# TensorE's step words in a relational GNN pass, loaded in mid-round instead of at the round's start

**Profile.** The page is one execution under the profiler, slowest core; times in us unless marked ns, Lnnn a source line. Parts: engine busy times, 40 slices in busy tenths (PEclk is TensorE's granted clock), DMA queues, the critical chain, the costliest instruction groups (busy, mean ns, idle before and its releaser), DMA issues. The chain is left out here.

```text
span 15584.2 us, 234541 instructions
## 1 busy us (share of the span) xinstructions
PE 9888.0 (63%) x59600; PEld 8866.2 (57%) x59600; DVE 7693.5 (49%) x17406; ACT 1836.2 (12%) x4779; POOL 8975.1 (58%) x9487
## 2 busy tenths in 40 slices
PE   3666666666666666666666666655666666666666
PEld 3555566666666555555555555554555555555555
DVE  4444344444444444434555555553555555555556
ACT  1000000000000000000000000003333333333333
POOL 4666655555555466665555555536655565565565
PEclk7777777888787777777888878777878888888888
DMA  5554344444444333333444444435666666666666
GB/s 128 117 116 103 68 85 87 87 87 88 85 88 86 69 67 68 67 69 80 86 86 86 86 85 85 84 87 160 188 178 185 184 190 186 180 192 186 180 186 190
DMA packets 1349027, 1836.55 MB, mean 118 GB/s; under 512 B 281751, under 2 KB 913264, under 8 KB 1341525
## 3 DMA queue, kind: packets, MB, share of 16 engines
q1 hardware_dynamic: 814865, 881.15, 22.6%
q0 software_dynamic: 300000, 634.20, 20.4%
q10 hardware_dynamic: 232911, 306.19, 5.9%
HBM read 1361.75 MB, written 458.67 MB: 117 GB/s over the span
## 5 line engine op out<-in xcount | busy, mean ns | idle before, releaser
L280 POOL DMA_INDIRECT p_g<-htab,src_i x6250 | 5905.3, 945 | 4397.4 <-ACTq L689 2456.7
L902 PE MATMUL p_pg<-p_g,p_oh 128*120 x33600 | 5478.1, 325 | 2080.0 <-issue 1731.4
L902 PEld LDWEIGHTS p_pg<-p_g,p_oh 128*120 128x120 f32 x33600 | 5061.6, 228 | 2465.9 <-issue 2426.0
L1275 POOL DMA_INDIRECT a_g<-xlw,src_i x3125 | 2981.6, 954 | 2125.5 <-SPq L1314 1119.6
L833 DVE SCALAR_TENSOR_TENSOR p_acc<-p_acc,cont,p_pg 120x129 f32<-120x129 f32 x3360 | 1163.6, 346 | 4820.2 <-PE p_pg L902 1842.3
L774 DVE SCALAR_TENSOR_TENSOR p_oh<-key,qbase,p_cols 128x600 f32<-128x600 f32 x3370 | 2808.0, 833 | 109.7 <-issue 55.4
L1779 PE MATMUL a_pg<-a_v,a_into 128*128 128x132 f32 x7000 | 1170.1, 326 | 1256.9 <-DVE A L1699 886.1
L1374 ACT ACTIVATE a_away<-a_dst,a_minus 128x640 f32 x727 | 602.8, 829 | 11321.5 <-issue 11109.0
L1779 PEld LDWEIGHTS a_pg<-a_v,a_into 128*128 128x128 f32 x7000 | 1060.9, 232 | 1318.9 <-issue 1233.8
L863 PE MATMUL p_pt<-ident,p_s 120*128 120x120 f32 x2100 | 383.1, 325 | 1414.5 <-DVE p_st L812 571.2
L1699 DVE TENSOR_TENSOR A<-a_pg,A 128x132 f32 x700 | 203.2, 290 | 1931.0 <-DMA x_dram<-A 1627.1
(11 more groups left out here) (233 smaller groups left out, 6660.6 us busy)
## 6 DMA issues: line engine op xcount, KB each, us to landing
a_xj<-xjw ACTq DMA_DIRECT2D x725, 330.0 KB
xjw<-a_g SPq DMA_DIRECT2D x625, 330.0 KB
partial<-p_acc SPq DMA_DIRECT2D x3360, 60.5 KB
a_dst<-in_dst_dram SPq DMA_DIRECT2D x625, 320.0 KB
p_s<-partial SPq DMA_DIRECT2D x2100, 60.5 KB
p_g<-htab,src_i POOLq DMA_INDIRECT x6250
a_g<-xlw,src_i POOLq DMA_INDIRECT x3125
a_xr<-xrw ACTq DMA_DIRECT2D x728, 66.0 KB
```

The lines of the kernel that those rows point to most:

```text
L280: pool.indirect_dma_start(rows[:, (k * G + q) * W:(k * G + q + 1) * W], None, table, bass.IndirectOffsetOnAxis(ap=src_i[:, g * G + q:g * G ...
L902: last = t.matmul(pg[bank(c, k)], onehot[b][:, q * KW:(q + 1) * KW], gath[:, ds(to + q * W, W1)], start=(q == 0), stop=(q == G - 1))
L1275: pool.indirect_dma_start(gbuf[k][:, q * W:(q + 1) * W], None, xlw, bass.IndirectOffsetOnAxis(ap=src_i[:, (SLOTS * i + k) * G + q:(SLOTS * ...
```

**Starting point.**

- time, median of 3 runs: 12209.23 us (12207.31 to 12219.34)
- profiled execution: its span: 15584.2 us
- PE, PEld busy: 9888.0 us, 8866.2 us
- DVE busy: 7693.5 us
- POOL busy: 8975.1 us
- ACT busy: 1836.2 us
- mean granted TensorE clock: 0.788 of full speed

**Computes.**

```python
# N = 12500 nodes, E = 400000 edges sorted by dst, 128 features
h = relu(layernorm(x))
x = x + rgcn2(relu(rgcn1(h)))     # twice: for every node and each of 10 relations the
                                  # mean of h[src], then einsum('nrd,rdo->no') + h @ root + b
h = relu(layernorm(x))
x = x + gat(h)                    # per edge: leaky_relu(xl[src] + xr[dst]) . att, softmax
                                  # over the edges of dst, weighted sum of xl[src], + bias
```

**Modification.** The ten words of a round are no longer loaded at its start. The first round loads three; behind step 2 of each round (and behind what `mean` issues there, a tile's products) ten are loaded, for steps 3 to 9 of this round and 0 to 2 of the next. The number of loads of ten stays one per round.

```diff
+WORDS_AT = 2
...
                         def body(j, c, chunk, early, steps_on=True):
                             i = at_round(j, c)
                             peel = isinstance(i, int) and i == 0
-                            if steps_on:
-                                packed = load(pe, PE_, qgroup, UN * i, UN, PTOP)
+                            if steps_on and peel:
+                                words.extend(load(pe, PE_, qgroup, 0, WORDS_AT + 1, PTOP))
                             for k in range(UN):
                                 if steps_on:
                                     s, b = UN * i + k, k % QLOOK
-                                    gp1, to = count(packed[k]), within(packed[k] >> 10, (QSLOTS - 1) * G * W)
+                                    word = words.pop(0)
+                                    gp1, to = count(word), within(word >> 10, (QSLOTS - 1) * G * W)
                                     pe.wait_ge(s_oh, s + 1)
                                     pe.wait_ge(s_here, gp1)
...
                                 mean(j, c, k)
                                 then.pe(pe, j, c, k)
+                                if steps_on and k == WORDS_AT:
+                                    words.extend(load(pe, PE_, qgroup, UN * i + k + 1, UN, PTOP))
+                        words = []
                         then.pe_start(pe)
                         all_rounds(pe, first, body)
```

**After the run.** Run time stayed within half a per cent, up by 0.35%.

The changed kernel took 12255.12 us (median of five runs, 12250.25 to 12265.69) against 12207.31 us for the kernel before in the same set (12205.42 to 12219.34): ratio 1.0035, 95% interval 1.0024 to 1.0045. That is 53 us over the forecast of 12,202 us and 20 us above the top of its range.

What follows compares the result with a forecast made beforehand. Gathers were taken as the bound: 11.72 ms, 11.98 ms with the single waits at pass starts, some 0.23 ms left for prologue, tails and slot waits of 12.21 ms; less 5 to 10 us gained, 12,202 us, range 12,110 to 12,235 us.

Steps and rivals of the forecast that it cites:

- the gathers bound the kernel: Relational and attention passes: 9375 GpSimd gathers at 1.25 us fill 11.72 ms of the 12.21 ms measured without the profiler.
- the 2456.7 us of waits for free slots: Gathers' waits for freed slots in the profile: not in the timed run, mostly made by the profiler's stretching of TensorE.
- TensorE's freed time: About 208 tile-reading rounds: about 0.6 us hidden each, 125 us in all, mostly becoming waits for gathers; 5 to 10 us gained.
- only GpSimd's waits for slots matter: Of TensorE's 125 us, only what falls into a stretch in which GpSimd waits for a slot comes through.
- 2.57 us of products would hide the load: Tile-reading rounds: the load moved behind 22 products taking 2.57 us lets TensorE hide about 0.6 us.
- three more live words might cost: Step three: three more live words, or a load behind a wait for the inverse sums, could cause a small loss.
- A loss over 0.2%: Whole kernel: slower by over 0.2%, chance 0.12, against 0.55 for within 0.2% and 0.33 for faster.

**Why the prediction was wrong.**

**The main cause.** In the second relational pass, in the rounds that read tiles, the load at a round's start had held TensorE's first three steps back, to no one's harm, as VectorE stands idle for 2.15 us there itself. Without it TensorE runs them at once and then stands idle for 3.83 us in one piece, until VectorE has copied the last part of the tile; the lower level of TensorE's clock, which had mostly met the first three steps, now meets the tile's transform (its products with the weights, behind step 2) and step 3, and in the round looked at they take 3.43 and 2.05 us instead of 2.35 and 1.26. VectorE's wait for step 3 grew from 0.70 to 2.00 us on average. Of these 1.30 us, 0.83 had been spent waiting for gathers; the others are added to the round, which takes 23.89 us where the gathers had set 23.42. Over 104 such rounds the sums fall behind, and the first gather of the attention pass waits 129.8 us for the end of the pass instead of 84.1, 46 us more. Twelve thrown-away products in the idle piece, and nothing else, brought the changed kernel back to 12209.9 us beside 12212.7 for the kernel before (0.9999, 0.9990 to 1.0008), with the transform at 2.44 us. "TensorE: Matmul & The Clock Gate" of the Trainium skill, section "HAM oscillation — how this bites in real kernels", tells of the same pattern in another kernel, a wait in every tile that leaves the next tile's products at the low clock. The trace agrees: a granted clock of 0.81 and then 0.62 in the 6 us that begin with the transform, 1.00 in the 3 us behind them.

**That the gathers bound the kernel: right for the kernel before.** The forecast took 9375 gathers at 1.25 us as 11.72 of the 12.21 ms. In an unstretched trace of the kernel before GpSimd waits for free slots 19.0 us in the relational passes, after the change 23.9 us. In the reading rounds of the second pass it stopped being so with the change: in 2000 us of them TensorE had waited 154.8 us for gathered rows before, and its idle time before all sums is 0.8 us after.

**That the 2456.7 us of waits for free slots, in the trace whose span is 15584.2 us, aren't in a timed run: right.** The same kernel profiled again has a span of 12208.5 us and 19.0 us of such waits.

**That TensorE's freed time would become waiting for the gathers and bring 5 to 10 us: the step that failed.** The prediction credited the move with about 0.6 us a round and let it end as waiting for gathered rows or as a small gain. It held in the first pass: in 2000 us of its reading rounds TensorE's waits for gathered rows rose from 215.8 to 297.4 us, and the rounds kept their length (853 and 854 steps). In the second pass the freed time became a longer wait for VectorE: before the transform 49.8 us in 2000 us before, 325.0 after. TensorE's idle time before step 0 went from 1.71 us a round to none, and the time came back as 3.3 us more before the transform (0.59 to 3.87). The sum took time on TensorE as a quantity that can be saved, and left out where in a round it then goes idle and what its clock does.

**That only GpSimd's waits for slots matter: a second gap.** The sums may fall behind by up to ten groups without a wait of GpSimd. The loss never showed in its sequence, only at the end of the pass, where no gather is left to hide it.

**That 2.57 us of products would hide the load: not so when they run at full speed.** With the filler products, 0.92 us of idle time stood between the transform and step 3. In the changed kernel, where the transform is slow, no idle time stands there (step 3 starts at once); with the load moved ahead of the transform, into the idle piece, the wait before the attention pass was 118.6 us, so most of the 46 us stayed, and whether the other 11 are the load's is not shown. It isn't harmless elsewhere: with a load at both places the transform took 2.35 us at full clock but began late, behind slow first steps, and the kernel took 12259.9 us beside 12212.7. "DMA: Bandwidth & Descriptors" of the Trainium skill, section "Latency and other measured facts", gives a tensor_load a floor of some 600 ns. The trace agrees: the gaps left behind the products, 0.92 and 1.18 us, lie above it.

**That three more live words might cost: not so.** With the load behind step 9, and the rest of the new code the same, the kernel took 12222.5 us beside 12223.2 (0.9999, 0.9990 to 1.0008).

**The chances.** A loss over 0.2% had 12%, for reasons near the right place (the load in front of step 3) and without the clock. The trace with the span of 15584.2 us gave no view of how tight a round of the second pass is; the slack between VectorE's chain and the pace of the gathers could have been set up from rounds there as a term of its own.

What stays open: why the first pass takes the same change without harm was not isolated in a run. The trace after has 0.1 us of idle time in front of its transforms in 2000 us, so no long idle piece forms there: in the round around 3010 us VectorE's last copy ends at 3010.19, while TensorE is still at step 2, and the transform follows at 3010.34. VectorE also has more to spare there: it stands idle 758.2 us before its sums in 2000 us, against 425.4 in the second pass.

**What to carry to other kernels.**

When an instruction that stalls an engine is moved off a place where the engine runs ahead, look at where the engine will be idle instead: one long idle piece in front of work that another engine waits for can cost more than several short ones. The clock of TensorE fell in both kernels, and over the whole span it was granted almost alike, 0.882 before and 0.884 after; what the change moved is which products the low level met. Look also at what the other engine is held by at the same place: here VectorE stood idle for 2.15 us at each round's start in every kernel, so an earlier TensorE had nothing to gain. A slow stretch cost little here where the other engine was held by something else, and was dear just before the sum that ended its wait. And where a deep ring of gathers hides a slow consumer, read the end of the pass, not the gathers' waits, to see whether it kept pace.

**What the runs showed of the hardware that was not expected.**

In the changed kernel the granted clock was still 1.00 while TensorE stood idle (6538 to 6541 us) and low only when the products had begun (0.81, then 0.62). That is not a rule: in the kernel before it was 0.82 from 6547 to 6548 us, with TensorE idle, and 0.50 when steps 0 to 2 began at 6548.45. The idle piece and the slow products it costs are different rows, and only the second lengthens the round. Filling the idle piece with products nobody needs, 2.78 us of them a round, cost no time and took 1.0 us off the transform (3.43 to 2.44).

A second load of ten words in each round, where the gathers leave TensorE time to spare, made the kernel 0.45% slower: the load that stood between the transform and step 3 left TensorE idle for 1.18 us in the round looked at, on the way that VectorE waits for.
